# A decoder of two layers on eight cores: half of the context's keys between the last sums of the scans, norms and attentions in another order

## What was changed

In the scans' last sums TensorE makes the keys of the context's first tile; the bank that this needs is freed by putting the ternary scale's sum in another. VectorE normalizes both tiles of every norm. The values' fold moves behind the ternary product. The bias is folded by 32-column products into four row groups whose copy (`bias_parts`) is summed by one product with ones. GpSimd normalizes quads 1 and 2 of the first attention and tile 0 of the second's last head. Score shifts are added behind the maxima. In the second attention ScalarE makes the roots (Ln, Exp) that GpSimd's power made, VectorE scales the queries, the keys of x are turned ahead of the first scores, and the values of the first pair stand on both sides of the last head's turn. The diff, cut:

```diff
 # GpSimd
-                    if t == 0:
-                        normed(n)
...
+            for quad in (1, 2):
+                pool.wait_ge(s["rinv"], quad + 1)
+                for r in range(4):
+                    p_row = pexp_of(quad)[:, r * SEQ:(r + 1) * SEQ]
+                    pool.tensor_scalar(p_row, p_row, rinv[:, r % 2, 2 * quad + r // 2:2 * quad + r // 2 + 1], 1.0, ALU.mult, ALU.mult).then_inc(s["p_normed_pool"], 1)
             add_bias(3, "bo1")
-            for head in range(H1 - 1):
+            for head in range(H1):
...
-                for t in range(T):
+                for t in range(T if head < H1 - 1 else 1):
 # ScalarE
+            def rms_root(k):
+                act.wait_ge(s["ms"], k + 1)
+                act.activation(rms[:, k, :], ms[:, k, :], ACT.Ln).then_inc(s["rms"], 1)
+                act.wait_ge(s["rms"], 2 * k + 1)
+                act.activation(rms[:, k, :], rms[:, k, :], ACT.Exp, scale=-0.5).then_inc(s["rms"], 1)
...
+            quad_turned(PAIRS + 1)
             quad_turned(PAIRS + 2)
+            quad_turned(PAIRS + 3)
             heads_out(PAIRS + 1, BK[0])
-            quad_turned(PAIRS + 3)
 # TensorE
-            for step in range(STEPS - LAG, STEPS - 1):
-                sum_step(step)
+            def context_keys(t):
+                for c in range(2):
+                    last = pe.matmul(SPARE[:, t * DM:(t + 1) * DM], c1_t[0:CK[c], c, t * P:(t + 1) * P], wkv1[0:CK[c], c, 0:DM], start=c == 0, stop=c == 1)
+                return last
+
+            sum_step(STEPS - 3)
+            pe.wait_ge(s["spare_saved"], job("vo") + 1)
+            context_keys(0)
+            sum_step(STEPS - 2)
...
-            rows_times(SPARE, c1_t, wkv1, kp=CK).then_inc(s["k1c_mm"], 1)
-
+            context_keys(1).then_inc(s["k1c_mm"], 1)
+
+            turn(0)
             for t in range(T):
                 pe.matmul(BK[t][:, 0:SEQ], ones[0:1, :], kb_row[:, :], start=True, stop=False, skip_group_check=True)
-            turn(0)
-            keep_warm(2, BK[2])
...
-            bias_through(0, 1)
             pe.wait_ge(s["v1c_saved"], 1)
             turn(1)
-            bias_through(1, 2)
+            keep_warm(2, BK[3])
...
-            bias_through(2, NH).then_inc(s["fold_mm"], 1)
+            for h in range(NH):
+                at = h % 4 * LAT
+                last = pe.matmul(BK[6][at:at + LAT, h // 4 * DM:(h // 4 + 1) * DM], uv_t[:, h, :], w_o[:, h, :], start=True, stop=True)
+            last.then_inc(s["fold_mm"], 1)
+            pe.wait_ge(s["w_lat"], 4)
             pe.wait_ge(s["k1c_t_saved"], 1)
-            keep_warm(4, BK[7])
+            for h in range(NH):
+
+                at = h % 4 * LAT
+                last = pe.matmul(BK[7][at:at + LAT, 0:DM], buv_rep[:, h, :], w_o[:, h, :], start=h < 4, stop=h >= 4)
+            last.then_inc(s["fold_mm"], 1)
             turn(2)
-            keep_warm(4, BK[7])
+            keep_warm(3, BK[2])
...
+            pe.wait_ge(s["fold_saved"], 4)
+            pe.matmul(BK[3][:, DM:2 * DM], ones[:, :], bias_parts[:, :], start=True, stop=True).then_inc(s["fold_mm"], 1)
...
             turn_p(PAIRS, 2, 2 * SEQ)
             turn_p(PAIRS + 1, 2, 2 * SEQ)
+            turn_p(PAIRS + 2, 2, 2 * SEQ)
             pe.wait_ge(s["pt_dve"], PAIRS + 2)
-            values1(0)
-            turn_p(PAIRS + 2, 2, 2 * SEQ)
+            pe.wait_ge(s["pt_act"], PAIRS + 1)
+            values1(0, 0, 2)
             turn_p(PAIRS + 3, 2, 2 * SEQ)
+            values1(0, 2, 4).then_inc(s["pv_mm"], 1)
+            pe.wait_ge(s["pt_dve"], QUADS)
+            pe.wait_ge(s["pt_act"], PAIRS + 3)
+            values1(1, 0, 4).then_inc(s["pv_mm"], 1)
 # VectorE
-                normed(1)
+                for t in range(T):
+                    normed(t)
...
             quad_norm(0, 4, SEQ)
             quad_max(2, D[0], 4)
+            quad_inverse(1)
+            shifted(2)
             quad_turned(0)
-            quad_norm(1, 4, SEQ)
             quad_max(3, D[1], 4)
+            quad_inverse(2)
+            shifted(3)
             quad_turned(1)
-            quad_norm(2, 4, SEQ)
             quad_norm(3, 4, SEQ)
...
             quad_inverse(PAIRS + 1)
+            quad_inverse(PAIRS + 2)
             quad_turned(PAIRS)
-            quad_inverse(PAIRS + 2)
+            quad_inverse(PAIRS + 3)
             quad_turned(PAIRS + 1)
-            quad_norm(PAIRS + 3, 2, 2 * SEQ)
```

More of the change, by code:

```diff
@@ L159 @@
     c_moments c_var c_rstd c_shifted c_normed gq_scaled c_ss c_ms c_rms k1c_normed
-    stats moments var rstd normed normed_pool turned turned_act turned_dve
+    stats moments var rstd normed turned turned_act turned_dve
     score0 max0 exp0 rinv0 p0_turned p0_act p0_dve out0_mm x_biased x_added ffn0_mm
@@ L164 @@
     pt_act pt_dve pv_mm o_act o_dve out1_mm
-    k1l_mm q1_mm v1l_mm v1l_act v1l_dve k_sq q_sq qss_mm k_ss ms rms k1l_normed k1l_turned q1_saved k1l_act k1l_dve
+    k1l_mm q1_mm v1l_mm v1l_act k_sq q_sq qss_mm k_ss ms rms k1l_normed k1l_turned q1_saved k1l_act k1l_dve
     gamma_ready p5_mm p5_saved h_mm gelu qt_mm qt_saved y_mm""".split()
@@ L254, in decoder_kernel @@
         scales = sb("scales", [P, 4])
-        after_soft = {**carve(soft_region, (("buv_rep", (P, NH, P)), ("k_sq", (P, T * DM)))),
+        after_soft = {**carve(soft_region, (("buv_rep", (P, NH, LAT)), ("k_sq", (P, T * DM)))),
                       **carve(soft_region[:, 3 * W:], (("tern", (P, 3, 2 * DM)), ("k_n", (P, T, DM))))}
@@ L269, in decoder_kernel @@
         shift = sb("shift_sb", [P, NH, T])
+        bias_parts = sb("bias_parts", [P, DM])
         negm = sb("negm", [P, H1, 4])
@@ L454, in _ @@
             pool.wait_ge(s["scanned"], counted(STEPS - 1))
-            pool.tensor_tensor(buv_rep[:, :, :], ones[:, :].unsqueeze(1).broadcast_to([P, NH, P]),
-                               lcols[:, COLS["buv"][0]:COLS["buv"][0] + NH].unsqueeze(2).broadcast_to([P, NH, P]), ALU.mult).then_inc(s["w_lat"], 1)
+            pool.tensor_tensor(buv_rep[:, :, :], ones[:, 0:LAT].unsqueeze(1).broadcast_to([P, NH, LAT]),
+                               lcols[:, COLS["buv"][0]:COLS["buv"][0] + NH].unsqueeze(2).broadcast_to([P, NH, LAT]), ALU.mult).then_inc(s["w_lat"], 1)
             pool.wait_ge(s["injected"], counted(STEPS - 1))
@@ L474, in inverse_root @@
                     pool.tensor_tensor(rstd[:, t:t + 1], var[:, t:t + 1], half_c[:, 0:1], ALU.pow).then_inc(s["rstd"], 1)
-                    if t == 0:
-                        normed(n)
[L478 to L482, removed]
             def add_bias(n, name):
-                pool.wait_ge(s["normed_pool"], n + 1)
-                pool.wait_ge(s["normed"], n + 1)
+                pool.wait_ge(s["normed"], T * n + T)
                 pool.tensor_tensor(x_sb[:, :, :], x_sb[:, :, :], row(name).unsqueeze(1).broadcast_to([P, T, DM]), ALU.add).then_inc(s["x_biased"], 1)
[L489 to L493, removed]
             pool.wait_ge(s["c_ms"], 1)
@@ L589, in spare @@
                 elif name == "ternary":
-                    last = copy(scales[:, 1:2], SPARE[:, 0:1])
+                    last = copy(scales[:, 1:2], CB[:, 0:1])
                 last.then_inc(s["spare_saved"], 1)
@@ L705, in _ @@
             copy(k1_t[:, :, 0:SEQ], SPARE.rearrange("p (c k) -> p c k", c=2)).then_inc(s["k1c_t_saved"], 1)
-            act.wait_ge(s["fold_mm"], 2)
+            act.wait_ge(s["fold_mm"], 1)
             prod = BK[2][QROW:QROW + LAT + 1, 0:NH * (LAT + 1)].rearrange("p (h n) -> p h n", h=NH)
[L708 to L711, removed]
             act.wait_ge(s["w_lat"], 4)
@@ L714, in _ @@
             act.activation(fold_q[QROW:QROW + LAT + 1, :, KEYW - 1:KEYW], prod[:, :, LAT:LAT + 1], ACT.Copy).then_inc(s["fold_saved"], 1)
+            for t in range(T):
+                inverse_root(2, t)
+            act.wait_ge(s["fold_mm"], 2)
+            act.activation(fold_v[:, :, :].rearrange("p c n -> p (c n)"), BK[6], ACT.Copy).then_inc(s["fold_saved"], 1)
+            act.wait_ge(s["fold_mm"], 3)
+            act.activation(bias_parts[:, :], BK[7][:, 0:DM], ACT.Copy, scale=1.0 / LAT).then_inc(s["fold_saved"], 1)
+            turned(2)
             act.wait_ge(s["kones"], 2)
@@ L748, in _ @@
             act.activation(k_sq[:, :], BK[6], ACT.Square).then_inc(s["k_sq"], 1)
+            def rms_root(k):
[3 more added lines that the diff above has]
+                act.activation(rms[:, k, :], rms[:, k, :], ACT.Exp, scale=-0.5).then_inc(s["rms"], 1)
+            rms_root(0)
             act.wait_ge(s["q1_mm"], 1)
             act.activation(q1_sq[:, :, :].rearrange("p c n -> p (c n)"), BK[7], ACT.Square).then_inc(s["q_sq"], 1)
[L751 to L754, removed]
+            act.wait_ge(s["v1l_mm"], 2)
+            act.activation(v1[:, 2:4, :].rearrange("p t d -> p (t d)"), BK[5], ACT.Copy).then_inc(s["v1l_act"], 1)
             act.wait_ge(s["k1l_turned"], 1)
             act.activation(k1_t[:, 0, SEQ:2 * SEQ], BK[4][:, 0:SEQ], ACT.Copy).then_inc(s["k1l_act"], 1)
```

(97 more changed lines are left out.)

21 lines of the change are left out of this document (removed).

## The program it belongs to

```python
x = x + mamba_two_ways(norm(x))             # 16 states a way: the scans
x = x + attention(norm(x), ctx)             # one head, 256 keys of the context
x = x + norm(x) @ (ternary(w) * scale)
x = x + latent_attention(norm(x))           # 8 heads, latent of 32, rotary part of 32
x = x + cross_attention(ctx, norm(x), mask) # 4 heads of 64; keys: the context's 256, then 256 of x
x = x + low_rank_ffn(norm(x))               # gelu

# in the cross attention:
q = ln @ Wq.T
kv = concatenate([xn @ Wkv.T, ln @ Wlkv.T])  # xn: the context's norm, ln: the norm of x
attn = softmax(rmsnorm(q) * SCALE @ rmsnorm(k).T, masked)
```

## Baseline

| | |
|---|---|
| time, median of 3 runs | 222.46 us (220.99 to 228.28) |
| profiled execution, its own time | 220.62 us |
| its span, slowest core | 218.7 us (cores: 213.6 to 218.7 us) |
| granted TensorE clock of its cores | 0.961 to 1.000 |

### Its profile

How to read it: one execution, slowest core, us unless ns; L and a number is a source line. 1 busy time by engine, 2 the same in 40 slices (tenths; PEclk the granted TensorE clock), 3 DMA queues, 4 the chain that set the end, 5 groups by cost and what they waited for, 6 DMA issues and landing times.

```text
span 218.7 us, 3457 instructions; the slowest of 8 cores (213.6 to 218.7 us)
## 1 busy us (share of the span) xinstructions
PE 193.9 (89%) x1268; PEld 149.9 (69%) x1270; DVE 151.4 (69%) x241; ACT 134.0 (61%) x321; POOL 112.8 (52%) x105
## 2 busy tenths in 40 slices
PE   8779996999899999999997999999579799779693
PEld 5456755898798788988886766688345587346461
DVE  3279379799969999999996559353696523963501
ACT  2464699882899999999974232532764232735051
POOL 0500079689987999999999325240000216250420
PEclk9889998599969999999999999999799999999999
DMA  4540799996130003000000000000000000000001
GB/s 129 158 149 2 139 252 315 327 357 238 48 99 0 1 10 137 1 3 0 0 3 0 0 0 0 4 0 0 0 3 1 0 0 3 0 0 0 3 0 48
DMA packets 2802, 13.30 MB, mean 61 GB/s; under 512 B 330, under 2 KB 994, under 8 KB 2530
## 3 DMA queue, kind: packets, MB, share of 16 engines
q1 hardware_dynamic: 2786, 13.09, 19.6%
HBM read 12.80 MB, written 0.29 MB: 60 GB/s over the span
## 4 chain that ended last, share of the span: by engine, by line
PE 51%; POOL 17%; DVE 12%; issue 9%; ACT 8%; DMA 2%; DVEq 0%; POOLq 0%
POOL ro_region L431 9%; PE ps L954 6%; PE ps L973 5%; POOL inject L419 5%; PE ps L828 2%; PE ps L800 2%; PE ps L1197 2%; PE ps L1266 2%; PE ps L844 2%; PE ps L1315 2%; DVE negm L1619 2%; PE ps L1048 2%; PE ps L1126 2%; DVE state L1444 2%; PE ps L840 2%
## 5 line engine op out<-in xcount | busy, mean ns | idle before, releaser
L431 POOL TENSOR_TENSOR ro_region<-state,b_region 128x1024 f32<-128x1024 f32 x20 | 47.4, 2386 | 1.4 <-PE ps L973 0.9
L629 ACT ACTIVATE soft_region<-delta_region,a_neg 128x255 f32<-128x255 f32 x96 | 40.3, 510 | 0.0
L954 PE MATMUL ps<-head_sb,inject 128*128 128x128 f32 x256 | 36.3, 287 | 2.3 <-DVE state L1444 1.7
L1444 DVE TENSOR_TENSOR_SCAN state<-soft_region,ps 128x1024 f32<-128x1024 f32 x16 | 35.9, 2272 | 1.9 <-PE ps L954 1.3
L954 PEld LDWEIGHTS ps<-head_sb,inject 128*128 128x128 f32 x256 | 30.9, 148 | 7.0 <-issue 4.6
L973 PE MATMUL ps<-head_sb,ro_region 128*128 128x128 f32 x256 | 34.4, 279 | 1.3 <-POOL ro_region L431 1.2
L973 PEld LDWEIGHTS ps<-head_sb,ro_region 128*128 128x128 f32 x256 | 29.3, 144 | 4.1 <-POOL ro_region L431 2.1
L482 POOL TENSOR_SCALAR ro_region<-x_sb,moments_sb,rstd_sb 128x256 f32<-128x256 f32 x5 | 6.1, 1218 | 38.3 <-ACT rstd_sb L655 38.1
L419 POOL TENSOR_SCALAR inject<-inproj_sb,bt 128x512 f32<-128x512 f32 x34 | 23.3, 702 | 0.1
L1444 DVE TENSOR_TENSOR_SCAN state<-b_region,ps 128x1024 f32<-128x1024 f32 (+1 forms) x9 | 18.4, 2041 | 2.2 <-issue 1.4
L560 ACT ACTIVATE inject<-inproj_sb,bt 128x512 f32<-128x512 f32 x28 | 18.8, 727 | 1.0 <-PE ps L954 1.0
(11 more groups left out here) (263 smaller groups left out, 359.9 us busy)
## 6 DMA issues: line engine op xcount, KB each, us to landing
layers_sb<-layers_dram SPq DMA_DIRECT2D x1, 4072.0 KB, 30.6
context_sb<-context_dram SPq DMA_DIRECT2D x1, 2517.0 KB, 18.9
b_region<-c_scratch SPq DMA_DIRECT2D x2, 768.0 KB, 7.1
inproj_sb<-inproj_dram SPq DMA_DIRECT2D x2, 512.0 KB, 6.0
b_region<-c_scratch SPq DMA_DIRECT2D x2, 512.0 KB, 5.7
proj_sb<-proj_dram SPq DMA_DIRECT2D x2, 256.0 KB, 4.8
b_region<-c_scratch SPq DMA_DIRECT2D x2, 256.0 KB, 4.4
rows<-rows_dram SPq DMA_DIRECT2D x1, 512.0 KB, 30.6
```

Of the source, the lines that this page charges most:

```text
L431: pool.tensor_tensor(chunks(readout[:, step % RO, :]), chunks(state[step % HBUF]), c_rows[:, n:n + 1, :].broadcast_to([P, CH, SEQ]), ALU.m ...
L629: last = act.activation(chunks(decay[step % DBUF])[:, c, lo:hi], chunks(delta[d])[:, c, lo:hi], ACT.Exp, scale=a_neg[:, d, at:at + 1])
L954: last = pe.transpose(INJECT[step % 2][:, c * SEQ + t * P:c * SEQ + (t + 1) * P], inject[:, step % INJ, t * DIN + c * P:t * DIN + (c + 1) ...
L1444: dve.tensor_tensor_scan(state[step % HBUF][:, lo:hi][:, way], decay[step % DBUF][:, lo:hi][:, way], INJECT[step % 2][:, lo:hi][:, way], 0 ...
```

## Forecast, written ahead of the run

The prediction took the tail behind the scans as one serial chain per core across four engines; its gains sum to 6.9 us, which from 222.46 us, less a little for new waits, gives 216.0 us, range 212.5 to 219.5.

## Timing with the edit

Change in run time: -3.8%.

The kernel after takes 212.93 us (median of 4 runs, 212.52 to 214.59). Against the kernel before the ratio is 0.962 (95% interval 0.951 to 0.972). The ratio compares only runs in the faster of two states that executions of a program on all eight cores show: 222.46 and 220.99 us of the kernel before, of which a fourth run took 238.56 us, and all four of the kernel after. Its profiled execution took 213.14 us, with a span of 211.1 us on the slowest core (208.3 to 211.1 us).

The account below looks back on a forecast made before the run.

Parts of the forecast that it names:

- A sum of 6.9 us off the tail: Serial chain per core behind the scans, from about 118 us on: all gains together 6.9 us, the scans untouched.
- Weight products, not the norms' engine, bound the second and third turns: TensorE's value folds (1.00 us) and bias products (2.59 us) ahead of these turns: second norm gains 1.4 us, third 0.8 us.
- VectorE paces the first attention of several heads: First attention's quads: GpSimd takes VectorE's 1.14 us of normalizing for two of four, but is slower; 1.2 us gained in all.
- The second attention 2.0 us: Second attention: last reciprocals no longer behind a copy, first pair's values split around the last turn; 2.0 us gained.
- the last norm 0.7 us: Last norm: GpSimd's 1.22 us of normalizing no longer stands between its two roots; 0.7 us gained.
- the fourth norm 0.2 us: Fourth norm, with VectorE normalizing both tiles: 0.2 us gained.
- Half of the context's keys: Keys behind the output projection (2.31 us): half moves into a TensorE wait; the following norm limits the gain to 0.6 us, not 1.15.
- a little taken off for new waits: Whole kernel: a small unstated deduction from the 6.9 us sum, giving 216.0 us.
- the clock named only as a danger: Both attentions: fewer fillers and longer TensorE waits spread the halved clock, some 12 us lost against 7 gained, 227.5 us; slower 0.04.

## Looking back

### Why the prediction was right, and where it fell short

The main cause: the serial tail behind the scans got 6.7 us shorter (93.81 to 87.10 us from the output projection on a core at the full clock), mainly through three reorderings, each shown by undoing it alone. With the weight products put back the end came 2.26 us later, with the end of the second attention put back 1.94 us, with the quads' normalizing put back on VectorE 1.03 us; with GpSimd normalizing tile 0 again 1.44 us, half of it in the last norm. The move that the change is named for, the context's keys, was worth 0.26 us. The five come to 6.9 us, but they need not add up: they overlap, and smaller moves were not undone by themselves.

- *A sum of 6.9 us off the tail.* Right: 6.7 us measured at the full clock.
- *Weight products, not the norms' engine, bound the second and third turns: 1.4 and 0.8 us.* Right: 1.49 and 0.68 us. With the products back and both tiles still on VectorE, the stretch ahead of the ternary product was 6.66 us, as in the kernel before. A further 0.40 us ahead of the quads' scores was not in the sum: 0.68 us of small products now stand behind the first quad's scores and two fillers went, while the sum of the bias parts (0.5 us) came in; that this is the whole reason is read from the timeline, not tested.
- *VectorE paces the first attention of several heads: 1.2 us.* Right, at 0.98 us; 1.0 us when undone.
- *The second attention 2.0 us, the last norm 0.7 us, the fourth norm 0.2 us.* Right: 2.89 us for the first two together (0.43 us of it at the first scores, ahead of which the order of products changed too) and 0.18 us. The last norm alone is 0.72 us, the end of the second attention undone as a whole 1.94 us. That the reciprocals and the split values are what gains there, as forecast, was not taken apart from the other moves undone with them.
- *Half of the context's keys, up to the limit that the following norm sets: 0.6 us.* Wrong in two steps, though 0.57 us were gained at the one-head attention's first scores. The keys are over-valued: with them put back alone the scores came only 0.25 us later; the other 0.32 us come from what else moved there (the turn ahead of the products with the key bias, two fillers gone), not taken apart. And what is gained there does not stay gained: at the first values 0.08 us were left, because GpSimd's bias add, which now came 1.25 us earlier, began just ahead of VectorE's second ternary comparison instead of near its end, and that comparison took 1.50 us instead of 0.54 us. With the add held back until the comparisons were made, the comparison took 0.54 us, and the end came 0.47 us earlier.
- *216.0 us from 222.46 us, with a little taken off for new waits; the clock named only as a danger.* Too high by 3.1 us, and only 0.4 us inside the range. The fall from 222.46 us was 9.5 us where 6.5 us were forecast, and 2.05 us of that is in neither trace: between the two profiled executions the time fell by 7.48 us (220.62 to 213.14 us), and the rest is how far these lie from the medians (222.46 and 212.93 us), scatter that no run here takes apart. About 0.9 us is the clock, counted only on the losing side. In the trace of the kernel before, the slowest core ran the third quad's scores at half the clock (granted 0.50; 2.08 us against 1.14 us on a core at 1.00), which cost 0.95 us; cores 0, 4, 5 and 6 had this. In the kernel after no core did, and on the slowest cores the tail is 7.6 us shorter (94.77 to 87.14 us), not 6.7.

What freed the quads of the halved clock is left open. TensorE's wait ahead of those scores fell from 2.24 to 1.28 us, because the second quad's scores were put behind small products, and the clock stayed up on all eight cores also with the weight products, or the quads' normalizing, put back. Those small products were not put back by themselves. In the second attention two of eight cores lost 1.6 us to the halved clock in the kernel before, none in the kernel after, and four of eight with the old order of its end back. With the weight products back, four cores lost 1.0 us there too, so the order is not the only condition.

Nor does the one trace of the kernel after show that the new order keeps the clock up. With the weight products, GpSimd's norms, the quads' normalizing or the end of the second attention put back, or the bias add held back, two or three cores of eight ran the one-head attention's first scores at a lowered clock (granted 0.56 to 0.66 where it was read) and lost 1.1 to 1.7 us; in the kernels before and after no core did. TensorE's order at that place is the new one in all five and in the kernel after, so its clean trace may in part be luck: the danger that the prediction named is there, in a smaller size.

### What to carry to other kernels

In a serial tail, put products that need nothing new where TensorE would wait anyway, and see who then ends last: ahead of two norms the products in the way cost 2.2 us, and which engine made the norms counted for 0.5 us up to there. Before a stage is made to start earlier, look at what VectorE and GpSimd will then do on SBUF at the same time: half of a microsecond gained ahead was lost in one comparison, and a wait on the engine that had time gave it back. Price a halved clock on both sides of a forecast: a slowest core that has it can lose it (0.95 us here), as well as the reverse; one trace does not tell which.

### What the runs showed of the hardware

GpSimd's add of two SBUF operands (128x512) and VectorE's comparison of an SBUF operand (128x512) hold each other up: 1.49 to 1.50 us for the comparison instead of 0.54 us, 1.47 to 1.48 us for the add instead of 1.28 us, on every core, and both at their own length again (0.54 and 1.27 us) when one waited for the other. The Trainium skill, "SBUF — State Buffer", section "Who interferes with whom", says that VectorE and GpSimd share a pair of ports as an exclusive lock, so that the one that comes second is blocked until the other's instruction is done. The trace agrees in the order: the comparison began 0.27 us behind the add and ended at 133.86 us, 0.29 us behind it. Why those 0.29 us are less than the 0.54 us that it takes alone is not shown. Which property of the comparison takes the shared pair, no run here shows.

The same order of work does not give the same clock on each core. In the kernel before, all eight cores have the wait of 2.24 or 2.25 us ahead of the third quad's scores, but only four ran those scores at half speed (1.96 to 2.08 us); two more ran the fourth quad's scores so (1.96 and 2.03 us), which cost them 0.2 us, and cores 2 and 7 kept the full clock there. Core 7:

```profile
151.76 1.14 PE L1173 MATMUL ps<-ro_region,b_region 64*128 64x256 f32 x8 [2.24 <-ACT b_region L722]
```

With GpSimd's bias add held back, the eight products of the one-head attention's first scores took 3.51 us on core 0 (granted clock 0.57 from 125.34 to 127.50 us) and 1.99 us on core 1 (granted 1.00):

```profile
125.34 3.51 PE L1082 MATMUL ps<-xc_region,ro_region 128*128 128x256 f32 x8
```

```profile
125.35 1.99 PE L1082 MATMUL ps<-xc_region,ro_region 128*128 128x256 f32 x8
```

The Trainium skill, "TensorE: Matmul & The Clock Gate", Part 1, says that a hardware block sets the clock, 1.2 or 2.4 GHz, by how busy TensorE has lately been. The trace agrees so far as halved stretches stand behind waits (2.24 us in the quads, 1.32 us in the second attention with its old order); that a wait of one length did it on some cores and not on others is what the runs add.
